# Slot rows that also carry the normalised row, in a graph layer with eight experts

## What was changed

The slot row grows from 132 to 258 numbers: 128 of the token's row, the probability, the token's number, and the normalised row made for the gate. Mean and reciprocal deviation are no longer in it. An expert's rows are loaded once, into one of three buffers (`nat`), in place of `natx` and `natr`. The transposes read the normalised row from there, with no work of ScalarE or of VectorE (`shifts`) ahead of them; the results are written over the row in `nat` and stored from it. The semaphores of the writes count by buffer in place of by group. The loop over the experts is unrolled in Python.

```diff
-W = 132
-MEAN, RSTD, PROB, TOKEN = 128, 129, 130, 131
+PROB, TOKEN, XN, W = 128, 129, 130, 258
+NATS = 3
...
             def norm_2(v):
                 dve.wait_ge(std2_ready, v + 1)
-                nc.vector.tensor_copy(pay[:, :, MEAN], mv2[:, :, 0])
-                nc.vector.reciprocal(pay[:, :, RSTD], std2[:]).then_inc(rstd2_ready, 1)
+                nc.vector.reciprocal(rstd2[:], std2[:]).then_inc(rstd2_ready, 1)
...
-                    last = nc.vector.tensor_scalar(xn2[:, j, :], pay[:, j, 0:D], mv2[:, j, 0:1], pay[:, j, RSTD:RSTD + 1],
+                    last = nc.vector.tensor_scalar(pay[:, j, XN:W], pay[:, j, 0:D], mv2[:, j, 0:1], rstd2[:, j:j + 1],
                                                    ALU.subtract, ALU.mult)
...
             def turn_xn2(v):
-                    last = nc.tensor.transpose(ps_x2[:, j * TP:(j + 1) * TP], xn2[:, j, :], ident[0:TP, 0:TP])
+                    last = nc.tensor.transpose(ps_x2[:, j * TP:(j + 1) * TP], pay[:, j, XN:W], ident[0:TP, 0:TP])
...
-        natx = [sb(f"natx{i}", [ROWS, BLOCKS, W]) for i in range(2)]
-        natr = [sb(f"natr{i}", [ROWS, BLOCKS, W]) for i in range(2)]
-        xs = [sb(f"xs{i}", [ROWS, BLOCKS, D]) for i in range(2)]
+        nat = [sb(f"nat{i}", [ROWS, BLOCKS, W]) for i in range(NATS)]
...
         def each(e, body):
-            body(0, 0)
-            with e.Fori(0, (E - 2) // 2) as i:
-                body(i * 2 + 1, 1)
-                body(i * 2 + 2, 0)
-            body(E - 1, 1)
+            for n in range(E):
+                body(n, n % 2)
...
-            def load_x(e, q):
-                if at(e, 2):
-                    sp.wait_ge(xs_ready, e * G - G)
-                sp.dma_start(natx[q][:], slots_v[e]).then_inc(natx_full[q], 16)
-
-            def load_r(e, q):
-                if at(e, 2):
-                    for g in range(G):
-                        wait_alone(sp, written[g], (e - 1) * (16 * GROUPS[g]))
-                sp.dma_start(natr[q][:], slots_v[e]).then_inc(natr_full[q], 16)
+            def load_x(e):
+                if at(e, NATS):
+                    sp.wait_ge(written[e % NATS], (e // NATS) * (16 * BLOCKS))
+                sp.dma_start(nat[e % NATS][:], slots_v[e]).then_inc(nat_full[e % NATS], 16)
...
-            def normalise(e, q, g):
-                ...
-                for k in range(GFIRST[g], GFIRST[g] + GROUPS[g]):
-                    last = nc.scalar.activation(xs[q][:, k, :], natx[q][:, k, 0:D], ACT.Identity,
-                                                scale=natx[q][:, k, RSTD:RSTD + 1], bias=shift[q][:, k:k + 1])
-                last.then_inc(xs_ready, 1)
...
             def result(e, q, g):
-                    dve.wait_ge(natr_full[q], of(e, q))
+                    dve.wait_ge(nat_full[e % NATS], landed(e))
...
-                if at(e, 1):
-                    dve.wait_ge(written[g], e * (16 * GROUPS[g]))
                 for k in range(GROUPS[g]):
-                    row = natr[q][:, GFIRST[g] + k, :]
-                    last = nc.vector.scalar_tensor_tensor(out=res[g][:, k, :], in0=ps_o[b][:, k, :], scalar=row[:, PROB:PROB + 1],
+                    row = nat[e % NATS][:, GFIRST[g] + k, :]
+                    last = nc.vector.scalar_tensor_tensor(out=row[:, 0:D], in0=ps_o[b][:, k, :], scalar=row[:, PROB:PROB + 1],
                                                           in1=row[:, 0:D], op0=ALU.mult, op1=ALU.add)
...
             def turn_x(e, q, g):
-                pe.wait_ge(xs_ready, e * G + (g + 1))
-                if not (type(e) is int and e == 0 and g == 0):
+                if e == 0 and g == 0:
+                    pe.wait_ge(nat_first, 16)
+                else:
+                    pe.wait_ge(nat_full[e % NATS], landed(e))
                     pe.wait_ge(xl_ready, e * G + g)
                 for k in range(GROUPS[g]):
-                    last = nc.tensor.transpose(ps_x[:, k * ROWS:(k + 1) * ROWS], xs[q][:, GFIRST[g] + k, :],
+                    last = nc.tensor.transpose(ps_x[:, k * ROWS:(k + 1) * ROWS], nat[e % NATS][:, GFIRST[g] + k, XN:W],
                                                ident[0:ROWS, 0:ROWS])
...
-                    nc.gpsimd.indirect_dma_start(out, bass.IndirectOffsetOnAxis(ap=token, axis=0), res[g][:, k, :], None,
-                                                 bounds_check=T - 1, oob_is_err=False).then_inc(written[g], 16)
+                    nc.gpsimd.indirect_dma_start(out, bass.IndirectOffsetOnAxis(ap=token, axis=0), row[:, 0:D], None,
+                                                 bounds_check=T - 1, oob_is_err=False).then_inc(written[e % NATS], 16)
```

More of the change, by code:

```diff
@@ L97, in stream @@
         rstd1 = sb("rstd1", [TP, TJ])
+        rstd2 = sb("rstd2", [TP, TJ])
         xn1 = sb("xn1", [TP, TJ, D])
-        xn2 = sb("xn2", [TP, TJ, D])
         xn1t = sb("xn1t", [P, U])
@@ L622, in experts @@
         yt = [sb(f"yt{i}", [P, GC]) for i in range(2)]
-        shift = [sb(f"shift{i}", [ROWS, BLOCKS]) for i in range(2)]
         ysum = sb("ysum", [P, E * G])
@@ L627, in experts @@
         ybads = sb("ybads", [P, 1])
-        res = [sb(f"res{i}", [ROWS, n, D]) for i, n in enumerate(GROUPS)]
         ps_1 = [pb(f"ps_1{i}", [P, GC]) for i in range(FC)]
@@ L635, in experts @@
         w_full = [sem(f"w_full{i}") for i in range(2)]
[L636 to L639, removed]
+        nat_full = [sem(f"nat_full{i}") for i in range(NATS)]
+        nat_first = sem("nat_first")
+        whi_ready, wlo_ready, x_turned = sem("whi_ready"), sem("wlo_ready"), sem("x_turned")
         xh_ready, xl_ready, up_made, relu_done = sem("xh_ready"), sem("xl_ready"), sem("up_made"), sem("relu_done")
         hh_ready, hl_ready, down_made, yt_ready = sem("hh_ready"), sem("hl_ready"), sem("down_made"), sem("yt_ready")
-        y_turned, res_ready, shift_ready = sem("y_turned"), sem("res_ready"), sem("shift_ready")
+        y_turned, res_ready = sem("y_turned"), sem("res_ready")
         y_stored = [sem(f"y_stored{i}") for i in range(2)]
         flagging, bad_counted = sem("flagging"), sem("bad_counted")
-        written = [sem(f"written{i}") for i in range(G)]
+        written = [sem(f"written{i}") for i in range(NATS)]
         ident = cst[:, IDENT:IDENT + P]
         def each(e, body):
-            body(0, 0)
-            with e.Fori(0, (E - 2) // 2) as i:
-                body(i * 2 + 1, 1)
-                body(i * 2 + 2, 0)
-            body(E - 1, 1)
+            for n in range(E):
+                body(n, n % 2)
         def at(n, least):
@@ L660, in of, with landed @@
         def of(e, par):
-            return (e // 2 + 1) * 16 if type(e) is int else (e + (2 - par)) * 8
+            return (e // 2 + 1) * 16
+        def landed(e):
+            return (e // NATS + 1) * 16
         def cols(g):
@@ L721, in body @@
                 if not (type(e) is int and e == E - 1):
-                    load_x(e + 1, 1 - q)
+                    load_x(e + 1)
                     load_w(e + 1, 1 - q)
@@ L725, in body @@
                     behind(e, q, g, STORE_LAG, store_y)
[L726 to L730, removed]
+            sp.dma_start(nat[0][:, 0:GROUPS[0], :], slots_v[0, :, 0:GROUPS[0], :]).then_inc(nat_first, 16)
+            sp.dma_start(nat[0][:, GROUPS[0]:, :], slots_v[0, :, GROUPS[0]:, :]).then_inc(nat_full[0], 16)
             each(sp, body)
@@ L800, in body @@
                     ahead(e, q, g, LEAD, x_high)
-                    ahead(e, q, g, LEAD + 1, normalise)
                     behind(e, q, g, DOWN_LAG, y_out)
@@ L807, in _ @@
             for g in range(LEAD):
-                normalise(0, 0, g)
-            for g in range(LEAD):
                 x_high(0, 0, g)
-            normalise(0, 0, LEAD)
             each(act, body)
@@ L838, in split_h @@
                                         ALU.subtract).then_inc(hl_ready, 1)
[L840 to L848, removed]
             def result(e, q, g):
@@ L853, in result @@
                 if g == 0:
-                    dve.wait_ge(natr_full[q], of(e, q))
+                    dve.wait_ge(nat_full[e % NATS], landed(e))
+                    if e == 0:
+                        dve.wait_ge(nat_first, 16)
                 dve.wait_ge(y_turned, e * G + (g + 1))
-                if at(e, 1):
-                    dve.wait_ge(written[g], e * (16 * GROUPS[g]))
                 for k in range(GROUPS[g]):
-                    row = natr[q][:, GFIRST[g] + k, :]
-                    last = nc.vector.scalar_tensor_tensor(out=res[g][:, k, :], in0=ps_o[b][:, k, :], scalar=row[:, PROB:PROB + 1],
+                    row = nat[e % NATS][:, GFIRST[g] + k, :]
+                    last = nc.vector.scalar_tensor_tensor(out=row[:, 0:D], in0=ps_o[b][:, k, :], scalar=row[:, PROB:PROB + 1],
                                                           in1=row[:, 0:D], op0=ALU.mult, op1=ALU.add)
@@ L867, in body @@
                     ahead(e, q, g, LEAD, x_low)
-                    if g == 0 and others:
```

(12 more changed lines are left out.)

## What the kernel has to compute

```
# x: 10000x128, adj: 10000x10000, item_feat: 10000x128, 8 experts, 128 -> 512 -> 128
h = item_feat @ W_item.T + b_item
x = x + relu(adj @ h + layernorm(x) @ W_user.T + b_user)
z = layernorm(x)                                   # (x - mean) / sqrt(var + 1e-5)
probs = softmax(z @ gate_w + gate_b);  idx = argmax(probs);  prb = probs[idx]
pos = running count of earlier tokens with the same idx;  kept = pos < 1563
buf[idx, pos] = z                                  # per expert, up to 1563 rows
y = relu(buf @ w1[e] + b1[e]) @ w2[e] + b2[e]      # per expert
x = x + nan_to_num(y[idx, pos] * prb * kept)
```

## Where the time went without the edit

| | before |
|---|---|
| median of 3 runs | 1481.99 us |
| span of the profiled execution | 1479.3 us |
| instructions | 24595 |
| PE / DVE / ACT / POOL busy | 93% / 84% / 72% / 18% |
| bytes moved by DMA | 453.09 MB |
| `slots<-fill`, 8 issues of 808.5 KB | 12.9 us to landing |
| `natx<-slots` and `natr<-slots`, 8 of each | 808.5 KB each (the first natx in two parts) |

### Its profile

How to read it: one execution, slowest core, us unless ns; L and a number is a source line. 1 busy time by engine, 2 the same in 40 slices (tenths; PEclk the granted TensorE clock), 3 DMA queues, 4 the chain that set the end, 5 groups by cost and what they waited for, 6 DMA issues and landing times. The chain is left out here.

```text
span 1479.3 us, 24595 instructions
## 1 busy us (share of the span) xinstructions
PE 1374.6 (93%) x6570; PEld 1150.7 (78%) x6570; DVE 1240.8 (84%) x2185; ACT 1059.6 (72%) x1353; POOL 271.7 (18%) x196
## 2 busy tenths in 40 slices
PE   6889999999999999999899999999999992889982
PEld 5778888888888888888788888888888881779872
DVE  4659999999999899999798999999999982678861
ACT  3547777787787777777677778777778771879860
POOL 0000201101001011011110110110110102268885
PEclk9999999999999999999999999999999996899995
DMA  9999999899999999999989989989989971545530
GB/s 283 290 309 394 332 383 356 325 398 337 341 389 333 344 384 332 349 384 324 344 324 367 368 334 384 354 332 401 335 336 402 332 295 47 136 125 162 162 104 21
DMA packets 162413, 453.09 MB, mean 306 GB/s; under 512 B 22147, under 2 KB 54942, under 8 KB 162340
## 3 DMA queue, kind: packets, MB, share of 16 engines
q1 hardware_dynamic: 152356, 444.33, 83.7%
q0 software_dynamic: 9984, 8.04, 1.9%
HBM read 428.15 MB, written 27.82 MB: 308 GB/s over the span
## 5 line engine op out<-in xcount | busy, mean ns | idle before, releaser
L239 ACT ACTIVATE a_hi<-raw 128x1000 fp32r<-128x1000 f32 x780 | 795.8, 1040 | 199.2 <-PE acc L515 160.3
L323 DVE TENSOR_TENSOR a_lo<-raw,a_hi 128x1000 fp32r<-128x1000 f32 x780 | 892.6, 1193 | 34.2 <-ACT a_hi L239 24.9
L513 PE MATMUL acc<-a_hi,h_hi 128*128 128x500 f32 x1580 | 638.8, 404 | 9.7 <-DVE a_lo L323 9.7
L514 PE MATMUL acc<-a_lo,h_hi 128*128 128x500 f32 x1580 | 615.4, 390 | 0.0
L515 PE MATMUL acc<-a_hi,h_lo 128*128 128x500 f32 x1580 | 615.4, 389 | 0.0
L513 PEld LDWEIGHTS acc<-a_hi,h_hi 128*128 128x128 f32 x1580 | 298.5, 189 | 81.4 <-DVE a_lo L323 22.3
L515 PEld LDWEIGHTS acc<-a_hi,h_lo 128*128 128x128 f32 x1580 | 297.9, 189 | 62.6
L514 PEld LDWEIGHTS acc<-a_lo,h_hi 128*128 128x128 f32 x1580 | 298.7, 189 | 57.7 <-issue 4.4
L588 POOL DMA_INDIRECT slots<-pay,slot_i x80 | 129.7, 1622 | 1120.2 <-DVE slot_i L437 919.8
L972 POOL DMA_INDIRECT out<-res,natr x112 | 141.8, 1266 | 75.0 <-DVE res L860 46.6
L760 ACT ACTIVATE hr<-ps,wgt 128x336 f32<-128x336 f32 (+1 forms) x128 | 68.0, 602 | 12.8 <-PE ps L924 7.4
(11 more groups left out here) (105 smaller groups left out, 991.9 us busy)
## 6 DMA issues: line engine op xcount, KB each, us to landing
raw<-adj_main SPq DMA_DIRECT2D x780, 500.0 KB, 7.4
slots<-fill SPq DMA_DIRECT2D x8, 808.5 KB, 12.9
natr<-slots SPq DMA_DIRECT2D x8, 808.5 KB
natx<-slots SPq DMA_DIRECT2D x7, 808.5 KB
xin<-x_in SPq DMA_DIRECT2D x20, 250.0 KB
itm<-item_t SPq DMA_DIRECT2D x39, 128.0 KB, 7.9
y_all<-yt SPq DMA_DIRECT2D x16, 224.0 KB
out<-pay SPq DMA_DIRECT2D x12, 250.0 KB
```

What stands on the lines that cost most here:

```text
L239: nc.scalar.activation(a_hi[c % SPLIT][:, 0:tiles(c) * U], source(c), ACT.Copy).then_inc(hi_ready, 1)
L323: nc.vector.tensor_tensor(a_lo[c % SPLIT][:, 0:n], source(c), a_hi[c % SPLIT][:, 0:n].bitcast(f32), ALU.subtract).then_inc(lo_ready, 1)
L513: nc.tensor.matmul(acc[par][:], wh, hi, start=(t == 0), stop=False)
L514: nc.tensor.matmul(acc[par][:], wh, lo, start=False, stop=False)
```

## Timing with the edit

Slower: a run takes 3.4% more time than it did.

| | before | after |
|---|---|---|
| median | 1481.3 us (4 runs) | 1531.42 us (4 runs, 1530.42 to 1532.8) |
| ratio | | 1.0336, 95% interval 1.032 to 1.0352 |
| span of the profiled execution | 1479.3 us | 1531.0 us |
| first load of an expert's rows is issued at | 1252.5 us | 1286.2 us |
| from there to the end | 226.8 us | 244.8 us |

The kernel is 50 us slower, and the two traces split that cleanly: 33.7 us are lost before the first expert load, 18.0 us behind it. In two executions that stand beside the experiments (1959.86 us of the kernel before, 1593.1 us with four result tiles) the granted clock was 0.65 and 0.84 where the others had 0.96 to 0.97, and the ratios leave them out.

The account below looks back on a forecast made before the run. It took data supply to bound the first block, TensorE to be saturated afterwards, and GpSimd's chain of row writes to set the end. Terms +10 +1 -6 = +5 us gave 1487 us, between 1473 and 1500 in 8 cases of 10.

Parts of the forecast that it names:

- The fills: First block: fill rows grow from 528 B to 1,032 B, and 10 us of the added DMA time reaches TensorE.
- 16 us of DMA at 406 GB/s and 20 us at 322: First block: time priced for the extra 6.3 MB that the fills write, at two data rates.
- 10 us reaches it: First block: part of the added fill time falls where TensorE has work; an estimated 10 us delays TensorE, never won back.
- The expert stage: Expert stage: normalising on ScalarE goes, waits of TensorE (3.9 us) and VectorE (10.2 us) end; taken as -6 us.
- No more than the other 11 us can be won: Expert stage: GpSimd's row writes set the end; of its 46.6 us waiting, 35.3 falls at the start, leaving 11 us.
- The scatters: Nineteen blocks where TensorE has its work ready: scatters carry 5 MB more, costing 1 us.
- The strongest other side: Larger fill rows move more efficiently, only 3 us reach TensorE, and the expert stage gains the whole 11 us: 1475 us.

## Review

### Why the prediction was wrong

The forecast was 1487 us, 5 us slower (range 1473 to 1500); the kernel took 1531.42 us, 50 us slower. The direction was right, the size was not, and two terms of the sum failed, the second of them in its sign. In the traces, 29.2 us are lost up to the end of the fills, some 4 us in the stream behind them and 18.0 us in the stage of the experts.

**The fills: +10 us forecast, 24 to 29 us measured. This is the main cause: the slot rows are initialised in twice the bytes, by stores of 1,032 B that moved at only 142 to 191 GB/s.** The forecast saw the place: in block 0 the item tiles that TensorE needs queue behind the fills, DMA is saturated, and what is lost there isn't won back. That mechanism held. With the wide rows alone put into the kernel before, it became 33 us slower (1509.79 us against 1476.59), and its first expert load was issued at 1285.6 us in place of 1252.5. The first scatter of token rows, which comes when the fills are over, moved from 172.2 to 201.4 us in the changed kernel, and to 196.1 to 196.9 in three more traces with the same fills. With its fills cut into pieces of 7,224 B, the bytes unchanged, that scatter was at 166.4 us and the first expert load back at 1252.2. The step that failed is the price, "16 us of DMA at 406 GB/s and 20 us at 322", and of that "10 us reaches it". 406 GB/s is the rate of adjacency tiles, and 322 that of a 10 us stretch in which tiles and fills were mixed. In the stretches where a fill has the engines, the trace of the kernel before already went down to 137 to 223 GB/s. At those rates, by an estimate, the extra 6.3 MB take 28 to 46 us, and the 24 to 29 us measured are at the low end of that. And there was little slack to take part of it: with a DMA share of 1.04 to 1.08 in windows of 20 us from 20 to 120 us, nearly every microsecond of DMA became one of the stream.

The rate is that low because of the form of the pieces, not of the bytes: one row of 1,032 B (528 B before) per piece. The same 12.9 MB in pieces of 7,224 B, or 16.1 MB in pieces of 1,280 B that start at multiples of 256 B, move without the dips to 150 GB/s. That doesn't make the added bytes free: the kernel before lost time by the same form, and it was not run with another one. The Trainium skill, "DMA: Bandwidth & Descriptors", section "How a descriptor splits into AXI transactions", says of reading that a transaction must start at an address that is a multiple of 256 B and that bytes fetched before the descriptor's own start still cost beats. The direction agrees with this case, where the rate in the fills is about 380 GB/s for the 1,280 B pieces and 142 to 191 for those of 1,032 B; whether that mechanism is at work in these stores, and makes a drop of this size, no run here shows. The same page of the Trainium skill, section "Queues, rings and completion order", says that on each DMA engine descriptors are consumed in ring order; this case is in line with it, the item tiles landing 10.5 us after their issue in place of 7.9 when the fills ahead of them doubled.

**The expert stage: -6 us forecast, +18.0 us measured.** The forecast compared work and bytes: ScalarE's normalising gone (47.1 us busy), one double load for two single ones, VectorE's 10.2 us wait ended. All of that came true. What it is worth was not measured by itself: with the fills cut into long pieces and a fourth row buffer the changed kernel is 5.7 us faster than the kernel before (ratio 0.9966, 0.9954 to 0.9977), but the kernel before has neither, and that 5.7 lies near the 6 forecast is luck. What the forecast missed is a wait that the change moves. Before, the load that fed the transposes needed only its rows to be normalised; the wait for the row writes stood at the second load, two groups later, which only the results needed. Afterwards one load serves both, so the transposes inherit the wait for the writes of three experts earlier. That load goes out when the last write has landed (1345.35 us for a write begun at 1340.30) and takes some 9 us, and TensorE was idle for 8.00 of them; y stores and weight loads stand behind it in the same in-order queue. With a fourth buffer and nothing else changed the stage took 219.2 us in place of 244.8 (226.8 in the kernel before). With four result tiles in place of two, so that the blocked y stores hold up nobody, it took 238.2 us: they are 6.6 us of the 25.6, the late load and what else queues behind it the rest. "No more than the other 11 us can be won" was a bound on the gain only; no bound was put on a loss, and the new order of the buffers was not followed for one turn.

**The scatters: +1 us forecast, not separated.** Some 4 us were lost in the changed kernel where they run: from the first to the last scatter, where no fill is left, the kernel before took 1077.0 us, the changed one 1081.3, and all seven traces with wider scatters 1079.6 to 1085.9. No run changes the scatters alone, there is one trace of the kernel before, and the kernel before took 1476.59 us on one chip and 1484.04 on another, so this share stays open.

**The strongest other side, that larger fill rows move at better efficiency,** was wrong for this width: the dips are as deep with 1,032 B as with 528 B. Rows of 1,280 B did move at a better rate, about 380 GB/s, but they are also more bytes: the first expert load was at 1265.3 us, still 12.8 us later than before the change.

**The clock** had no term in the sum, and part of both losses passes through it. TensorE's busy time, whose ends are modelled, grew for the same instructions: from 1199.3 to 1209.0 us up to the first expert load and from 175.3 to 179.3 behind it, 13.7 us in all. In the changed kernel TensorE was busy 11.19 us of the 20 from 20 to 40 us, while data were late, and from 39 to 44 us the granted clock was 0.50, the lower of the two levels (1.2 and 2.4 GHz); from 1345 to 1355 us, with TensorE idle for 8 us, it was 0.69 in the mean. With the fills in long pieces and four row buffers the two busy times were 1200.6 and 165.0 us. So the lower clock came and went with the waits, and is no cause beside them; how much of the 50 us it added was not isolated.

### What to carry to other kernels

Price added DMA bytes at the rate of the very transfer that grows, read in a stretch where it has the engines, not at the rate of the stream around it; and look at the size and the start address of its pieces: with the same bytes in another form the first expert load went out 34 us earlier. Where two loads are merged into one, list the waits of both: the merged load has the strictest of them and the earliest deadline, and whatever stands behind it in an in-order queue inherits the wait. One more buffer may then be worth more than the work that the merging saves: here it took 25.6 us off the stage of the experts.

### What the runs showed of the hardware

Stores from SBUF to DRAM in pieces of 528 B and of 1,032 B, one behind the other, brought the rate down to 137 to 223 and 142 to 191 GB/s; pieces of 1,280 B at multiples of 256 B at some 380 (lowest 272), with adjacency loads between them, and pieces of 7,224 B (no multiple of 256) at some 400 (lowest 271). A rate that is nearly the same for 528 and 1,032 B doesn't look like a fixed price per piece, and 1,280 B rows without the loss speak against length. The starts and ends are what is left as the likely reason, argued and not isolated; which of the two costs the time stays open. During all of it the DMA engines show as fully busy, so the busy share alone can't tell a slow form from a full load; the GB/s beside it can.
